# Expert rows scaled by their gate on the way out of PSUM, and added in DRAM to the first norm's rows by an accumulating scatter

### What does this kernel compute?

```python
x = layernorm(x + attention(x))                 # the first norm, 4096 rows of 128
logits = x @ wg.T + bg
vals, idx = top_k(logits, 2)                    # two experts a token
weights = softmax(vals) at idx, else 0          # the two gates
out = 0
for e in range(8):
    g = x @ Wgate[e].T
    u = x @ Wup[e].T
    h = g * sigmoid(g) * u
    out = out + h @ Wdown[e].T * weights[:, e:e+1]
x = layernorm(x + out)                          # the second norm, the output
```

### What does the change do?

Each row of `first_norm` in DRAM gets two more columns, the token's two gates, written by a DMA of their own once the gates are known. A gather therefore brings the gates with the row, and VectorE picks the one that belongs to the slot. ScalarE's copy out of PSUM becomes two copies, one for each 128 rows, that scale by it. A second store puts the first norm's rows also into `second_sum`, and the scatters add into it in the DMA (`compute_op=ALU.add`) at the token's row. Before each tile's scatters GpSimd waits until both scatters of the tile before have landed, since both may add to one row. At the end eight loads bring the finished sums, and the products and additions there are gone.

```diff
@@ -82,8 +82,8 @@
         qk_dram = dram("qk_parts", (3, 2, P, T), BF16)
         fac_dram = dram("mask_factors", (P, 2, 3 * NF, 64), F16)
         o_dram = dram("head_outputs", (NH, HD + 1, T))
-        x1_dram = dram("first_norm", (T, H))
-        y_dram = dram("expert_rows", (2 * T + ET * TW, H))
+        x1_dram = dram("first_norm", (T, H + 2))
+        z_dram = dram("second_sum", (T + EB * P, H))
 
 
...
@@ -379,21 +384,23 @@
             sp.dma_start(rconst, a["c_route"]).then_inc(S["route_loaded"], 16)
             for b in range(0, B, 2):
                 sp.wait_ge(S["x1_ready"], 4 * b + 8)
-                sp.dma_start(x1_dram[b * L:(b + 2) * L, :].rearrange("(t p) c -> p t c", p=P),
+                sp.dma_start(x1_dram[b * L:(b + 2) * L, 0:H].rearrange("(t p) c -> p t c", p=P),
                              x1[:, 4 * b:4 * b + 8, :]).then_inc(S["x1_stored"], 16)
+                sp.dma_start(z_dram[b * L:(b + 2) * L, :].rearrange("(t p) c -> p t c", p=P),
+                             x1[:, 4 * b:4 * b + 8, :]).then_inc(S["z_stored"], 16)
+            sp.wait_ge(S["gates_ready"], 1)
+            sp.dma_start(x1_dram[:, H:].rearrange("(t p) c -> p t c", p=P), gatew).then_inc(S["gates_stored"], 16)
 
             for r in range(XR):
                 sp.wait_ge(s2["y_scattered"][r], 32 * (ET // XR))
             for k in range(NT // YT):
-                wait(sp, S["z_ready"], k - 3)
-                for s in range(2):
-                    at = s * T + k * YT * P
-                    sp.dma_start(yg[k % 4][s], y_dram[at:at + YT * P, :].rearrange("(t p) c -> p t c", p=P)
-                                 ).then_inc(s2["yg_loaded"][k % 4], 16)
+                at = k * YT * P
+                sp.dma_start(zg[k], z_dram[at:at + YT * P, :].rearrange("(t p) c -> p t c", p=P)
+                             ).then_inc(s2["zg_loaded"][k], 16)
             for k in range(NT // YT):
                 sp.wait_ge(S["out_ready"], YT * (k + 1))
                 sp.dma_start(out[k * YT * P:(k + 1) * YT * P, :].rearrange("(t p) c -> p t c", p=P),
-                             z_all[:, YT * k:YT * (k + 1), :]).then_inc(S["stored"], 16)
+                             zg[k]).then_inc(S["stored"], 16)
             sp.wait_ge(S["stored"], 16 * (NT // YT))
 
...
@@ -808,8 +815,11 @@
             def y_copy(r, i):
 
                 act.wait_ge(S["down_done"], 2 * i + 2)
-                nc.scalar.copy(yo[r].rearrange("p (n c) -> p n c", n=2),
-                               yp[:].rearrange("p (n c) -> p n c", n=2)[:, :, 0:H]).then_inc(S["yo_ready"], 1)
+                act.wait_ge(S["gate_ready"], i + 1)
+                for n in range(2):
+                    last = A(yo[r][:, n * H:(n + 1) * H], yp[:, 512 * n:512 * n + H], ACT.Copy,
+                             scale=rowgate[:, r, n:n + 1])
+                last.then_inc(S["yo_ready"], 1)
 
             x_high(0, 0)
 
...
@@ -919,11 +929,13 @@
                 wait_alone(pool, S["pool_turn"], S["xT_ready"], i - XR + 1)
                 for n in range(2):
                     nc.gpsimd.indirect_dma_start(
-                        xs[r][n], None, x1_dram,
+                        xs[r][:, n], None, x1_dram,
                         bass.IndirectOffsetOnAxis(ap=gidx[r][:, n:n + 1].bitcast(U32), axis=0)
                     ).then_inc(s2["xs_loaded"][r], 16)
 
             pool.wait_ge(S["x1_stored"], 16 * B // 2)
+            pool.wait_ge(S["z_stored"], 16 * B // 2)
+            pool.wait_ge(S["gates_stored"], 16)
             for i in range(AHEAD):
                 gather(i, i)
 
@@ -934,22 +946,14 @@
                     if not (peeled and i + AHEAD >= ET):
                         gather((r + AHEAD) % XR, i + AHEAD)
                     wait_alone(pool, S["pool_turn"], S["yo_ready"], i + 1)
+                    if r or not (peeled and i == 0):
+                        wait_alone(pool, S["pool_turn"], s2["y_scattered"][(r - 1) % XR], 32 * (g + (1 if r else 0)))
                     for n in range(2):
                         nc.gpsimd.indirect_dma_start(
-                            y_dram, bass.IndirectOffsetOnAxis(ap=sidx[r][:, n:n + 1].bitcast(U32), axis=0),
-                            yo[r][:, n * H:(n + 1) * H], None).then_inc(s2["y_scattered"][r], 16)
+                            z_dram, bass.IndirectOffsetOnAxis(ap=sidx[r][:, n:n + 1].bitcast(U32), axis=0),
+                            yo[r][:, n * H:(n + 1) * H], None, compute_op=ALU.add).then_inc(s2["y_scattered"][r], 16)
 
             loop(pool, 0, ET // XR, expert, True)
-
-            for k in range(NT // YT):
-                pool.wait_ge(s2["yg_loaded"][k % 4], 32 * (k // 4 + 1))
-                nc.gpsimd.tensor_tensor(
-                    yg[k % 4][1], yg[k % 4][1],
-                    gatew[:, NT + YT * k:NT + YT * (k + 1)].unsqueeze(2).broadcast_to([P, YT, H]), ALU.mult
-                ).then_inc(S["y1_ready"], 1)
-                pool.wait_ge(S["y1_ready"], 2 * k + 1)
-                nc.gpsimd.tensor_tensor(yg[k % 4][1], yg[k % 4][1], x1[:, YT * k:YT * (k + 1), :], ALU.add
-                                        ).then_inc(S["y1_ready"], 1)
 
 
...
@@ -1172,8 +1176,8 @@
 
             dve.wait_ge(S["edelta_ready"], 1)
             link(V.tensor_scalar(edp[:], edl[:], 1.0, None, ALU.add))
-            link(V.reciprocal(gatew[:, 0:NT], edp[:]))
-            V.tensor_tensor(gatew[:, NT:2 * NT], gatew[:, 0:NT], edl[:], ALU.mult)
+            link(V.reciprocal(gatew[:, :, 0], edp[:]))
+            V.tensor_tensor(gatew[:, :, 1], gatew[:, :, 0], edl[:], ALU.mult).then_inc(S["gates_ready"], 1)
 
             link(V.tensor_copy(pos_i, slotf[:].rearrange("p s t -> p (s t)")))
             V.tensor_scalar(pos_m, pos_i, P - 1, None, ALU.bitwise_and)
@@ -1201,14 +1205,17 @@
             dve.wait_ge(S["table_step"], 2 * NT // OG)
             link(V.tensor_copy(result, sm[1][:, EB:2 * EB]))
             link(V.scalar_tensor_tensor(result, sm[1][:, 0:EB], float(P), result, ALU.mult, ALU.add))
-            link(V.tensor_scalar(source, result, float(T + P) - 0.5, float(-T), ALU.is_ge, ALU.mult))
-            link(V.tensor_tensor(source, source, result, ALU.add))
+            link(V.tensor_scalar(which[:, :, 1], result, float(T + P) - 0.5, 1.0, ALU.is_ge, ALU.mult))
+            V.tensor_scalar(which[:, :, 0], which[:, :, 1], -1.0, 1.0, ALU.mult, ALU.add)
+            link(V.scalar_tensor_tensor(source, which[:, :, 1], float(-T), result, ALU.mult, ALU.add))
             link(V.tensor_scalar(source, source, float(-P), 0.0, ALU.add, ALU.max))
 
 
             def take_source(r, i):
 
                 wait(dve, S["xT_ready"], i - XR + 1)
+                V.tensor_copy(whichr[:, r].rearrange("p n s -> p (n s)"),
+                              which[:].rearrange("p e s -> p (e s)")[:, bass.ds(4 * i, 4)])
                 V.tensor_copy(gidx[r], source[:, bass.ds(2 * i, 2)]).then_inc(S["meta_ready"], 1)
 
             def take_result(r, i, g):
@@ -1220,6 +1227,15 @@
                 dve.wait_ge(S["xhi_ready"], i + 1)
                 V.scalar_tensor_tensor(xT[r % 2][1], banks[2][:, 0:TW], SX, xT[r % 2][0], ALU.mult, ALU.subtract
                                        ).then_inc(S["xlo_ready"], 1)
+
+            def row_gate(r, i):
+
+                dve.wait_ge(S["xT_ready"], i + 1)
+                V.tensor_tensor(picked[:, r], xs[r][:, :, H:], whichr[:, r], ALU.mult).then_inc(S["pick_ready"], 1)
+                dve.wait_ge(S["pick_ready"], i + 1)
+                wait(dve, S["yo_ready"], i - XR + 1)
+                V.tensor_tensor(rowgate[:, r], picked[:, r, :, 0], picked[:, r, :, 1], ALU.add
+                                ).then_inc(S["gate_ready"], 1)
 
             def h_mul(h, i):
                 dve.wait_ge(S["silu_done"], 2 * i + h + 1)
@@ -1230,9 +1246,9 @@
             for i in range(AHEAD):
                 take_source(i, i)
             link(V.scalar_tensor_tensor(spare_row, result, 0.5, spare_row, ALU.is_lt, ALU.mult))
-            link(V.tensor_tensor(result, result, spare_row, ALU.add))
-            link(V.tensor_scalar(result, result, float(-P), None, ALU.add))
+            link(V.tensor_tensor(result, source, spare_row, ALU.add))
             x_low(0, 0)
+            row_gate(0, 0)
 
             def expert(g):
                 peeled = isinstance(g, int)
@@ -1244,21 +1260,17 @@
                     if not (peeled and i + 1 >= ET):
                         x_low((r + 1) % XR, i + 1)
                     h_mul(0, i)
+                    if not (peeled and i + 1 >= ET):
+                        row_gate((r + 1) % XR, i + 1)
                     h_mul(1, i)
 
             loop(dve, 0, ET // XR, expert, True)
 
 
             def add_up(k):
-                dve.wait_ge(s2["yg_loaded"][k % 4], 32 * (k // 4 + 1))
-                dve.wait_ge(S["y1_ready"], 2 * k + 2)
+                dve.wait_ge(s2["zg_loaded"][k], 16)
                 for t in range(YT * k, YT * (k + 1)):
```

(34 more changed lines are left out.)

### What did one profiled run look like?

One profiled execution on the slowest core, in us unless ns is written; L12 is line 12 of the kernel. 1 busy time (PEld: TensorE's weight loads), 2 busy tenths in 40 slices (PEclk: granted clock), 3 DMA queues, 4 the chain that ended last, 5 costly groups with the idle time before them and its releaser, 6 DMA issues.

```text
span 868.0 us, 17940 instructions
## 1 busy us (share of the span) xinstructions
PE 708.2 (82%) x5188; PEld 341.7 (39%) x5189; DVE 549.6 (63%) x1199; ACT 533.7 (61%) x705; POOL 489.9 (56%) x384
## 2 busy tenths in 40 slices
PE   6676999999999999999999994734599999998700
PEld 2411222222222222222222222623498888887700
DVE  5694877787877877777777604969334343433366
ACT  5533888888888888888888767722243433333315
POOL 4572564646455564646556716107577777777562
PEclk9856999999999999999999997855799999999955
DMA  4654564232332323232232212300111211113154
GB/s 131 205 174 144 185 213 123 69 83 65 80 77 69 75 67 78 63 84 72 75 74 70 53 32 77 116 25 0 36 51 53 51 51 52 51 48 51 43 170 121
DMA packets 56246, 72.85 MB, mean 84 GB/s; under 512 B 14036, under 2 KB 37076, under 8 KB 55828
## 3 DMA queue, kind: packets, MB, share of 16 engines
q1 hardware_dynamic: 50228, 60.48, 24.4%
q0 software_dynamic: 5120, 10.50, 4.6%
q10 hardware_dynamic: 864, 1.45, 0.6%
HBM read 36.77 MB, written 18.58 MB: 64 GB/s over the span
## 4 chain that ended last, share of the span: by engine, by line
PE 64%; DVE 11%; DMA 7%; ACT 6%; issue 6%; POOL 4%; SPq 1%; ACTq 0%; POOLq 0%; DVEq 0%
PE bank L487 14%; PE bank L504 13%; PE bank L495 13%; PE bank L641 11%; PE bank L654 6%; PE bank L430 2%; ACT o_sb L767 2%; DVE wgate L1256 2%; DMA v_all<-first_norm,arena 2%; DMA fac<-mask_factors 2%; DVE arena L1187 2%; ACT arena L786 1%; POOL v_all L921 1%; DVE arena L1190 1%; DVE mask L1227 1%
## 5 line engine op out<-in xcount | busy, mean ns | idle before, releaser
L1014 DVE TENSOR_REDUCE neg_max<-bank 128x1 f32<-128x512 f32 x512 | 330.2, 686 | 104.0 <-PE bank L422 103.1
L754 ACT ACTIVATE arena<-bank 128x1024 f32<-128x1024 f32 x256 | 260.9, 1024 | 88.6 <-PE bank L495 74.9
L865 POOL TENSOR_TENSOR l_buf<-e_buf,l_buf 128x1024 f32<-128x1024 f32 x32 | 75.2, 2351 | 174.1 <-ACT e_buf L714 174.1
L422 PE MATMUL bank<-arena 48*128 48x512 bf16 x512 | 167.3, 398 | 5.0 <-DVE neg_max L1014 3.6
L504 PE MATMUL bank<-arena 50*128 50x512 bf16 x512 | 155.2, 383 | 0.0
L487 PE MATMUL bank<-arena,v_cur 128*9 128x512 f32 x1024 | 133.9, 594 | 20.4 <-ACT o_sb L767 20.2
L495 PE MATMUL bank<-mask,fold 128*64 128x512 f16 x1024 | 137.4, 388 | 8.7 <-DMA arena<-m_parts 8.1
L1227 DVE SCALAR_TENSOR_TENSOR mask<-bank,mask 128x512 f32<-128x512 f32 x80 | 55.4, 692 | 116.3 <-ACT mask L819 116.3
L641 PE MATMUL bank<-e_buf,arena 128*128 128x256 f16 x960 | 120.0, 276 | 9.9 <-DVE mask L1227 6.2
L641 PEld LDWEIGHTS bank<-e_buf,arena 128*128 x960 | 93.6, 99 | 24.5 <-issue 13.3
L819 ACT ACTIVATE mask<-bank 128x512 f32<-128x512 f32 x80 | 47.8, 597 | 88.0 <-PE bank L641 88.0
(11 more groups left out here) (178 smaller groups left out, 737.8 us busy)
## 6 DMA issues: line engine op xcount, KB each, us to landing
mask<-arena SPq DMA_DIRECT2D x128, 128.0 KB, 2.3
arena<-qk_parts SPq DMA_DIRECT2D x60, 96.0 KB
wup<-expert_rows SPq DMA_DIRECT2D x16, 256.0 KB, 3.2
arena<-qk_parts SPq DMA_DIRECT2D x60, 64.0 KB
qk_parts<-arena SPq DMA_DIRECT2D x4, 768.0 KB, 5.5
qk_parts<-wup SPq DMA_DIRECT2D x4, 768.0 KB, 5.8
head_outputs<-o_sb SPq DMA_DIRECT2D x128, 18.0 KB
arena<-qk_parts SPq DMA_DIRECT2D x68, 32.0 KB
```

The costliest lines, as they stand in the source:

```text
L422: mm(sm[c % 2], qs[r][0:MROW, b * L + c * P:b * L + (c + 1) * P], ks[r][0:MROW, b * L:(b + 1) * L], start=True, stop=True).then_inc(S["sm_ ...
L754: A(probs[kc][:, half * 1024:(half + 1) * 1024], st[half][:], ACT.Exp, scale=TPMS).then_inc(S["exp_done"], 1)
L865: nc.gpsimd.tensor_tensor(l_buf[:], e_buf[par][:], l_buf[:], ALU.subtract).then_inc(S["mask_sub"], 1)
L1014: V.tensor_reduce(neg_max[:, r, c16:c16 + 1], sm[c16 % 2], AX.X, ALU.max, negate=True).then_inc(S["sm_done"], 1)
```

### How fast was the old version?

| | before |
|---|---|
| median of three runs | 870.53 us |
| profiled execution: time, span | 869.94 us, 868.0 us |
| 620 to 700 us (expert tiles): PE, DVE, ACT, POOL busy | 76.27, 32.35, 31.79, 58.44 us of 80 |
| the same stretch: granted clock, DMA | 1.00, 49 GB/s |
| 825 to 868 us (after the last scatter): PE, DVE, ACT, POOL busy | 0.00, 29.54, 14.79, 18.67 us of 43 |
| the same stretch: DMA | 147 GB/s |

### What did the forecast say?

GpSimd was taken to bound the expert tiles, unchanged; 823.0 + 3.5 + 0.5 + 0.5 + 3.2 + 1.3 + 20 + 2.3 gave 854.3 us. With 2 us taken back, the forecast was set at 859 us, range 851 to 886.

### Did it help?

New time over old: 1.0459, so slower.

The changed kernel takes 910.01 us, the median of four runs (908.89 to 912.89), against 870.54 us before. The ratio is 1.0459, with a 95% interval from 1.0433 to 1.0484. The profiled execution has a span of 907.8 us, where it was 868.0.

What follows compares the result with a forecast made beforehand.

Steps and rivals of the forecast that it cites:

- the loop was to stay at about 5.1 us a tile: 40 expert tiles: GpSimd sets the pace, gets no added instruction, so a tile still takes about 5.1 us.
- a late landing, 889 us: Expert tiles: adding scatter lands only after 4.6 us, loop 5.9 us a tile, 889 us; slower overall had chance 0.36.
- The wait for the scatters of the tile before: Expert tiles: adding scatters land in an estimated 3 to 3.7 us, inside the 3.84 us before the next tile's first scatter.
- The gain behind the loop: Stretch from 823.0 to 868: loads halve from 16 to 8, VectorE's 17.3 us and GpSimd work go; 13.7 us less.
- 27.3 us (854.3 less 827.0): After the last landing: the sum's remaining terms, 0.5, 3.2 load, 1.3 statistics, 20 for eight groups, and 2.3 us.
- my three terms, 0.28, 0.5 and 1.9: Per group of four tiles at the end: ScalarE root 0.28, VectorE reply about 0.5, four scalings 1.9 us or less; given as 2.5.
- The first load: Behind the loop, ahead of the eight groups: a load of 3.2 us.
- 2 for the small additions: Taken back from the gain: 2 us for the loop's small additions, wider gathered rows and 4,096 tiny gate writes.
- 1.75 for the later landing and the second copy: End of the loop: last scatter lands 3.5 us from 823.0, against 2.25 for a plain one, plus 0.5 for the second copy.

### Why was the prediction wrong?

The forecast was 859 us, in a range from 851 to 886. The kernel took 910.01 us, against 870.54 before.

**The main cause.** An accumulating indirect scatter costs GpSimd, which issues it, 1.60 us, a plain one 0.99 us, and GpSimd was the engine that set the pace of the 40 expert tiles: before the change it issued four indirect DMAs a tile back to back, 5.14 us, with nothing but 0.3 us between them. Two of the four became 0.61 us dearer, so a tile takes 6.43 us (the gathers, some 0.02 us longer each, add a little). With the additions alone taken out of the changed kernel, all else kept, it took 857.38 us in place of 910.01; with them in half of the scatters 882.69 us. 48.7 of the 52 us between the first two are the longer issues themselves.

**The step that failed: since the change adds no GpSimd instruction, the loop was to stay at about 5.1 us a tile.** The count of instructions does stay the same, but I took the duration of a plain scatter for the adding one, and asked for the price of the addition only in its landing. No row of before holds an accumulating DMA, so its issue was as unknown as its landing, and it was the one on an engine without slack. The only way to the slow side that I named was a late landing, 889 us, and even that lay outside my own range. The time came out beyond both, through another term. The Trainium skill, in "DMA: Bandwidth & Descriptors", section "Anatomy of one DMA — SWDGE (gpsimd) path", puts descriptor generation down as small, against a fixed cost of some 2 us, most of which is the wait until the write is confirmed as landed; the runs here show that for a stream of such DMAs the issue is what counts, 0.99 or 1.60 us each, while 2.2 to 3.4 us of landing are hidden in the settled loop.

**The wait for the scatters of the tile before** was to stay hidden: a landing of 3 to 3.7 us, an estimate with no row behind it, against the 3.84 us from a tile's second scatter to the next tile's first. In the settled loop it did stay hidden, but not by that sum. The landing took 3.2 to 3.4 us, and 0.7 us more, which the prediction left out, pass from there to the next start: 3.9 to 4.1 us, more than 3.84. It fitted because the adding scatter's own longer issue had stretched the 3.84 us to 4.50 (643.22 to 647.72). That part of the outcome is luck. With the odd tiles adding into a tensor of their own and the wait moved to two tiles before, the period stayed at 6.42 us and the time at 901.09 us. The last four tiles have no gathers between them, and I missed that: there the wait binds, 5.8 us a tile, and costs about 8 us. With plain scatters these tiles wait too and come every 4.25 us. The Trainium skill, in "DMA: Bandwidth & Descriptors", section "Rules for kernel authors", says that an accumulate reads its destination and writes it later with nothing held in between, so the wait can't simply be left out; no run here tried that.

**The gain behind the loop** came, and a little more. From the last landing to the end I had put 27.3 us (854.3 less 827.0) in place of 42.75, a gain of 15.4; it was 26.0, a gain of 16.8. The groups of four token tiles follow each other every 2.28 us, where I had reckoned 2.5 (my three terms, 0.28, 0.5 and 1.9, in fact add up to 2.7): the four scalings take 1.65 us and the reply 0.44. The first load takes 2.87 us against 3.2.

**The rest of the change.** With plain scatters (the additions left out, all else kept) the kernel took 857.38 us, close to the forecast of 859, but part of that is two misses that cancel. The stretch behind the last landing gained 16.9 us, some 1.5 more than the forecast; the last landing came 4.7 us later than before the change (829.91 against 825.25), where 3.75 us had been allowed: 2 for the small additions, 1.75 for the later landing and the second copy. The 4.7 us are not those terms: 1.7 of them pass ahead of the first scatter and 3 in the waits of the last four tiles. In the settled loop the wider rows of 520 bytes and the added operations of ScalarE and VectorE cost next to nothing, 5.15 us a tile against 5.14. The gates' DMA landed 7.6 us after its issue at 583.4 us, long before the first gather at 611.75.

### What carries over to other kernels?

Before work is moved into a DMA, look at which engine issues it and whether that engine has slack: here the addition in the scatter freed GpSimd, VectorE and eight loads at the end, worth 16.8 us once, and charged 0.61 us for each of 80 issues on an engine that was already issuing back to back. Equal numbers of instructions aren't equal times; an operation of a kind that the profile doesn't hold needs a price for its issue as well as for its landing. And a wait that is hidden in the loop because something else stands in between must be looked at again where the loop drains.

### What I had not expected of the hardware

The adding scatters go out in many more packets. The pages' rows of the software DMA queue (packets, MB, share of 16 engines), of the changed kernel, of that with half of the scatters adding, and of that with plain scatters:

```profile
q0 software_dynamic: 14080, 10.58, 9.9%
```

```profile
q0 software_dynamic: 9600, 10.58, 7.0%
```

```profile
q0 software_dynamic: 5120, 10.58, 4.7%
```

The bytes are the same, but 40 adding scatters bring 4,480 packets more, 112 each. A plain indirect DMA of 128 rows makes 32 packets (5,120 over 160), an adding one 144. The sizes of all packets, in the changed kernel and in that with plain scatters, show which:

```profile
DMA packets 69254, 72.96 MB, mean 80 GB/s; under 512 B 18084, under 2 KB 51364, under 8 KB 68836
```

```profile
DMA packets 60294, 72.96 MB, mean 85 GB/s; under 512 B 18084, under 2 KB 41124, under 8 KB 59876
```

From 512 bytes up to 2 KB the 80 additions bring 10,240 packets more, 128 each, one for every row; from 2 to 8 KB they take away 1,280, 16 each. So a plain scatter goes out in 16 packets that hold several rows each, and an adding one in a packet for each row of 512 bytes; the 16 packets that remain in both are under 512 bytes.

The Trainium skill ("DMA: Bandwidth & Descriptors", section "SWDGE vs HWDGE vs iDMA") says that for this path GpSimd itself computes the descriptors and appends them to rings in SBUF; that the additional 0.61 us is the writing of more of them fits the packets, but no run here shows it apart. A busy queue doesn't explain it: the very first adding scatter, at 628.08 us with no other ahead of it, took 1.62 us too, and the first scatters of the last four tiles, each issued after all before it had landed, 1.56 to 1.58 us.
